# The last group of each layer as chunks of 128 consecutive edges in an edge convolution

**Trace summary.** One profiled execution on the slowest core, in us unless ns is written; L12 is line 12 of the kernel. 1 busy time (PEld: TensorE's weight loads), 2 busy tenths in 40 slices (PEclk: granted clock), 3 DMA queues, 4 the chain that ended last, 5 costly groups with the idle time before them and its releaser, 6 DMA issues.

```text
span 2127.2 us, 38152 instructions
## 1 busy us (share of the span) xinstructions
PE 1440.6 (68%) x6587; PEld 742.7 (35%) x6587; DVE 1281.8 (60%) x3305; ACT 1267.1 (60%) x2823; POOL 1565.9 (74%) x1662
## 2 busy tenths in 40 slices
PE   6850888766766676688888888688888888800000
PEld 2320445333333333344444444344444444400000
DVE  7990666333333333566666666466666666668777
ACT  7960555444444444455555555466666666678888
POOL 7777777777777776677777777577777777667776
PEclk9985999888888988899999999899999999955555
DMA  7859997333323332344444344255555555545555
GB/s 165 176 136 303 263 269 194 66 63 65 62 62 62 62 62 61 71 80 78 79 79 80 79 79 80 57 102 105 107 107 103 108 104 106 101 128 154 153 155 140
DMA packets 498184, 239.60 MB, mean 113 GB/s; under 512 B 346219, under 2 KB 467824, under 8 KB 498152
## 3 DMA queue, kind: packets, MB, share of 16 engines
q0 software_dynamic: 52704, 64.96, 18.6%
q1 hardware_dynamic: 284096, 88.07, 17.2%
q10 hardware_dynamic: 161352, 86.23, 15.1%
HBM read 142.62 MB, written 95.54 MB: 112 GB/s over the span
## 4 chain that ended last, share of the span: by engine, by line
POOL 44%; issue 25%; DMA 18%; PE 6%; DVE 3%; ACTq 2%; ACT 1%; SPq 1%; POOLq 1%; DVEq 0%
POOL rows L582 37%; DMA rows<-edge_rows,idx 9%; POOL paired_rows L605 5%; PE hidden_ps L767 3%; DMA idx<-start_of 3%; POOL rows L629 2%; DMA rows<-x_in,idx 1%; ACTq L879 1%; PE feat_ps L709 1%; DVE arena L1163 1%; DMA xi_rows<-rows 1%; DMA idx<-dst_row 1%; ACT arena L847 1%; DVE arena L1183 1%; ACTq L884 1%
## 5 line engine op out<-in xcount | busy, mean ns | idle before, releaser
L582 POOL DMA_INDIRECT rows<-edge_rows,idx x784 | 740.6, 945 | 267.9 <-issue 225.5
L767 PE MATMUL hidden_ps<-arena,w_sb 128*128 128x512 f32 x1176 | 602.4, 636 | 36.8 <-ACT arena L847 26.2
L582 POOL DMA_INDIRECT rows<-node_table,idx x392 | 370.0, 944 | 119.5 <-issue 118.6
L855 ACT ACTIVATE arena<-value_ps,b_sb 64x256 f32<-64x256 f32 x588 | 275.8, 469 | 298.8 <-PE value_ps L735 287.5
L871 ACT ACTIVATE arena<-hidden_ps,b_sb 128x512 f32<-128x512 f32 x588 | 395.1, 686 | 85.9 <-PE hidden_ps L767 70.1
L709 PE MATMUL feat_ps<-ident,rows 128*128 128x128 f32 x1176 | 202.8, 298 | 329.3 <-DMA rows<-edge_rows,idx 126.2
L847 ACT ACTIVATE arena<-feat_ps 64x512 f32<-64x512 f32 (+1 forms) x294 | 174.4, 593 | 377.6 <-PE feat_ps L709 300.6
L735 PE MATMUL value_ps<-arena,w_sb 128*64 128x256 f32 x2352 | 345.1, 417 | 0.3 <-ACT arena L871 0.3
L1089 DVE TENSOR_TENSOR_SCAN arena<-arena,feat_ps 64x512 f32<-64x512 f32 (+1 forms) x196 | 250.4, 1278 | 156.4 <-PE feat_ps L709 151.9
L1117 DVE TENSOR_TENSOR_SCAN arena<-mask_ps,arena 65x512 f32<-65x512 f32 x196 | 250.6, 1278 | 141.0 <-ACT arena L855 137.9
L709 PEld LDWEIGHTS feat_ps<-ident,rows 128*128 128x128 f32 x1176 | 135.0, 148 | 559.7 <-issue 286.2
(11 more groups left out here) (113 smaller groups left out, 1217.8 us busy)
## 6 DMA issues: line engine op xcount, KB each, us to landing
edge_rows<-made_all ACTq DMA_DIRECT2D x392, 128.0 KB
rows<-edge_rows SPq DMA_DIRECT2D x196, 128.0 KB
rows<-edge_rows,idx POOLq DMA_INDIRECT x980
node_table<-arena ACTq DMA_DIRECT2D x7, 1848.0 KB, 20.4
arena<-x_in ACTq DMA_DIRECT2D x7, 1792.0 KB, 11.6
early<-x_in SPq DMA_DIRECT2D x28, 448.0 KB
next_rows<-early SPq DMA_DIRECT2D x28, 448.0 KB
rows<-x_in SPq DMA_DIRECT2D x98, 128.0 KB
```

Source lines behind the costliest of these rows:

```text
L582: pool.indirect_dma_start(out=places[:, t, :], out_offset=None, in_=table, in_offset=bass.IndirectOffsetOnAxis(ap=idx[k][:, t:t + 1], axis ...
L767: pe.matmul(hidden_ps[:, h, :], w1_sb[:, l, h * P:(h + 1) * P], feat[b][:, :], start=True, stop=True).then_inc(hidden_made, 1)
L855: last = act.activation(value[b][0:D, e * G // 2:(e + 1) * G // 2], value_ps[e * D:(e + 1) * D, :], ACT.Identity, bias=b2_sb[e * D:(e + 1) ...
```

**Timings so far.**

| what | us |
|---|---|
| median of 3 runs (2129.21 to 2132.11) | 2131.65 |
| the profiled execution's own time | 2128.92 |
| its span in the profile | 2127.2 |
| GpSimd busy | 1565.9 (74%) |
| TensorE busy | 1440.6 (68%) |
| VectorE busy | 1281.8 (60%) |
| ScalarE busy | 1267.1 (60%) |
| one gather of GpSimd with the pause behind it | 0.94 + 0.30 |
| end of layer 0: last gather issued, first gather of layer 1 | 840.95, 856.39 |
| end of layer 1: last gather issued, first gather of layer 2 | 1345.19, 1361.22 |
| end of layer 2: last gather issued, first gather of the last stage | 1849.40, 1868.75 |

**Task.**

```python
N = E = 50000; D = 64; L = 3          # edges sorted by dst
def _edge_conv(x, src, dst, w1, bb1, w2, bb2):
    xi = x[dst]
    xj = x[src]
    m = jnp.concatenate([xi, xj - xi], axis=-1)
    h = jax.nn.relu(m @ w1 + bb1) @ w2 + bb2          # 128 -> 256 -> 64
    agg = jax.ops.segment_sum(h, dst, num_segments=N)
    cnt = jax.ops.segment_sum(jnp.ones((dst.shape[0],), h.dtype), dst, num_segments=N)
    return agg / jnp.maximum(cnt, 1.0)[:, None]
y = x
for l in range(L):
    y = _edge_conv(y, src, dst, W1[l], b1[l], W2[l], b2[l])
    if l < L - 1:
        y = jax.nn.relu(y)
return _layernorm(x + y)
```

**Modification.**

`FULL` = 97 groups stay as they are. What is left, 336 edges, becomes `TAIL` = 3 chunks of 128 consecutive edges (the last has `LAST` = 80), and in layer 1, which ends with the first 512 edges, 4 chunks. A chunk is one gather of far rows and one step of the pipeline with 128 columns (or 80) in place of 512. Layers 0 and 2 now have 100 steps and layer 1 has 101, in place of 98. In layer 0 a chunk also gathers its near rows by `dst`.

The chunks need their lists with one edge per partition. Four strided loads bring the two ends of `dst` at the start (2x384 + 2x512 words), and other lists are turned through a small table in DRAM. At the start of layer 1 its first group, which takes the places found by layer 0's chunks, gets its list that way too.

```diff
+FULL = NG - 1
+TAIL = -(-(E - FULL * G) // P)
+LAST = E - FULL * G - (TAIL - 1) * P
+STEPS = (FULL + TAIL, FULL + T, FULL + TAIL)
...
 # SyncE, start
+            for a in range(2):
+                sp.dma_start(tail_dst[:, a, :], bass.AP(dst_line.tensor, 1 + FULL * G + a, [[1, P], [P, TAIL]]), allow_slow_non_contiguous=True)\
+                    .then_inc(chunk_line_in, 16)
+                sp.dma_start(head_dst[:, a, :], bass.AP(dst_line.tensor, 1 - a, [[1, P], [P, T]]), allow_slow_non_contiguous=True)\
+                    .then_inc(chunk_line_in, 16)
             sp.wait_ge(index_made, 1)
             sp.wait_ge(edges_in, 48)
+            sp.dma_start(tiled(turned_lists[0, :]), src_i[:, cols(FULL)]).then_inc(tail_src_stored, 16)
...
 # VectorE, start
+            dve.wait_ge(chunk_line_in, 16 * 4)
+            dve.tensor_tensor(tail_run_end[:, :], tail_dst[:, 0, :], tail_dst[:, 1, :], ALU.not_equal).then_inc(run_end_made, 1)
+            dve.tensor_tensor(head_run_end[:, :], head_dst[:, 0, :], head_dst[:, 1, :], ALU.not_equal).then_inc(run_end_made, 1)
...
 # ScalarE, start: the rows past the last edge are filled with zeros
+            for l in (0, L - 1):
+                act.dma_start(edge_rows[l][E:R, :].rearrange("(p a) d -> p (a d)", a=2),
+                              zeros16[0:(R - E) // 2, 0:4 * edge_rows[l].shape[1]].bitcast(F32)).then_inc(zero_row_in, 16)
...
 # SyncE, between layer 0 and layer 1
-                        sp.wait_ge(places_kept, NG)
+                        sp.wait_ge(places_kept, STEPS[0])
+                        sp.dma_start(in_chunks(turned_lists[2, :])[:, 0:TAIL], tail_end_of[:, :], allow_slow_non_contiguous=True).then_inc(tail_end_stored, 16)
...
+                    if l == 1:
+                        sp.wait_ge(tail_end_stored, 16)
+                        sp.dma_start(idx[0][0:TAIL * P // T, :], tiled(turned_lists[2, :])[0:TAIL * P // T, :]).then_inc(idx_loaded[0], 16)
...
 # GpSimd, a step of a layer
+                    if is_chunk(n):
+                        u = chunk(l, n)
+                        pool.wait_ge(turned, steps_before(l) + n - SLOTS + 1)
+                        if l == 0:
...
+                            gather_chunk(k, x, tail_dst[:, 0, u:u + 1], near_half(l, k))
...
+                        gather_chunk(k, table, (tail_src, head_end_of, tail_start_of)[l][:, u:u + 1], far_half(l, k))
+                        return
...
 # TensorE, a step
+                        if is_chunk(n):
+                            last = pe.transpose(feat_ps[k % 2][:, 0:P], rows[k][:, 0, 0:2 * D], ident[:, :])
...
-                            pe.matmul(hidden_ps[:, h, :], w1_sb[:, l, h * P:(h + 1) * P], feat[b][:, :],
+                            pe.matmul(hidden_ps[:, h, 0:span(l, n)], w1_sb[:, l, h * P:(h + 1) * P], feat[b][:, 0:span(l, n)],
...
 # ScalarE, a step (layer 2 stores the other half of a chunk's rows one step later, as before)
+                    if runs(l, g) and is_chunk(g):
+                        h = span(l, g)
+                        act.dma_start(edge_rows[l][chunk_row(l, g):chunk_row(l, g) + h, 0:D], made[s][0:h, 0:D]).then_inc(made_stored[s], 16)
...
 # VectorE, a step of layers 0 and 1
+                        dve.tensor_tensor_scan(along(l, sums[b][0:D + 1, 1:w + 1]), mask_ps[b][0:D + 1, 0:w],
+                                               along(l, value[b][0:D + 1, 0:w]), carry, ALU.mult, ALU.add).then_inc(summed, 1)
...
 # VectorE, a chunk's step of layer 2: two scans in place of one
+                            dve.tensor_tensor_scan(sums[b][0:D, 1:w + 1], mask_ps[b][0:D, 0:w], value[b][0:D, 0:w],
+                                                   sums[1 - b][0:D, w_last:w_last + 1], ALU.mult, ALU.add).then_inc(tail_summed, 1)
+                            dve.tensor_copy(sums[b][0:D, 0:1], sums[1 - b][0:D, w_last:w_last + 1]).then_inc(carried, 1)
...
+                            dve.scalar_tensor_tensor(value[1 - b][D:P, 0:w], mask_ps[b][0:D, 0:w], 0.0,
+                                                     sums[b][0:D, 0:w], ALU.is_equal, ALU.mult).then_inc(behind_made, 1)
+                        w, w_last = span(l, m - 1), span(l, m - 2)
+                        dve.tensor_tensor_scan(sums[b][D:P, 1:w + 1], mask_ps[b][D:P, 0:w], value[b][D:P, 0:w],
+                                               sums[1 - b][D:P, w_last:w_last + 1], ALU.mult, ALU.add).then_inc(summed, 1)
```

More of the change, by code:

```diff
@@ L77, with full_uses, uses, uses_before @@
 SHARE = (OH_ROUNDS - 1) // PIECES
-def uses(k):
-    return -(-(NG - k) // SLOTS)
+def full_uses(k, count=FULL):
+    return -(-(count - k) // SLOTS)
 def early_uses():
     return EARLY // SLOTS
-def behind_uses(k):
-    return sum(1 for m in range(1, NG + 1) if m % SLOTS == k)
+def uses(l, k):
+    return full_uses(k, STEPS[l])
+def uses_before(l, k):
+    return sum(uses(j, k) for j in range(l))
+def steps_before(l):
+    return sum(STEPS[:l])
+def behind_uses(k):
+    return sum(1 for m in range(1, STEPS[L - 1] + 1) if m % SLOTS == k)
+def gathers_of_tail(l, k, before=STEPS[1]):
+    return sum(2 if l == 0 else 1 for n in range(FULL, min(STEPS[l], before)) if n % SLOTS == k)
+def gathers_before(l, k):
+    return T * early_uses() + sum(T * full_uses(k) + gathers_of_tail(j, k) for j in range(l))
 def program(nc, x, src, dst, dst_next, dst_prev, dst_line, dst_line_back, w1, b1, w2, b2, out):
@@ L302, in program @@
         places_kept = sem("places_kept")
+        chunk_line_in = sem("chunk_line_in")
+        tail_src_stored = sem("tail_src_stored")
+        tail_src_in = sem("tail_src_in")
+        head_end_stored = sem("head_end_stored")
+        head_end_in = sem("head_end_in")
+        tail_end_stored = sem("tail_end_stored")
+        tail_summed = sem("tail_summed")
+        own_back = sem("own_back")
         feat_copied = sem("feat_copied")
@@ L342, in has_step, with runs, is_chunk, chunk @@
         def has_step(l, n):
-            return exists(n) or (l == L - 1 and isinstance(n, int) and n == NG)
+            return runs(l, n) or (l == L - 1 and isinstance(n, int) and n == STEPS[l])
+        def runs(l, n):
+            return not isinstance(n, int) or 0 <= n < STEPS[l]
+        def is_chunk(n):
+            return isinstance(n, int) and n >= FULL
+        def chunk(l, n):
+            return T - 1 - (n - FULL) if l == 1 else n - FULL
+        def chunk_row(l, n):
+            return (0 if l == 1 else FULL * G) + chunk(l, n) * P
         def over_groups(eng, step, lag=0, first=1, size=SLOTS, count=NG, peel=0):
@@ L361, in over_layer @@
             if l:
-                over_groups(eng, lambda i, k: step(i, k, False), lag=lag, first=first)
+                over_groups(eng, lambda i, k: step(i, k, False), lag=STEPS[l] - LOOPED + lag, first=first, count=LOOPED)
                 return
@@ L371, in over_layer, with gathered_by, indexes_before @@
                     step(n // SLOTS, n % SLOTS, None)
-            with eng.Fori(early_uses(), NG // SLOTS) as i:
+            with eng.Fori(early_uses(), LOOPED // SLOTS) as i:
                 for k in range(SLOTS):
                     step(i, k, True)
-            for n in range(NG // SLOTS * SLOTS, NG + lag):
+            for n in range(LOOPED, STEPS[l] + lag):
                 step(n // SLOTS, n % SLOTS, True)
-        def gathers_before(l, k):
-            return early_uses() + l * uses(k)
+        def gathered_by(l, i, k):
+            n = i * SLOTS + k
+            if is_chunk(n):
+                return gathers_before(l, k) + T * full_uses(k) + gathers_of_tail(l, k, n + 1)
+            return gathers_before(l, k) + T * (i + 1)
+        def indexes_before(l, k):
+            return early_uses() + l * full_uses(k)
         def nears_before(l, k):
-            return early_uses() + (l - 1) * uses(k) if l else 0
+            return early_uses() + uses_before(l, k) - uses(0, k) if l else 0
         def near_half(l, k):
@@ L399, in wait_alone, with span, back_span, mask_of @@
                 eng.sem_inc(passed[eng.engine], 1)
+        def span(l, n):
+            if not is_chunk(n):
+                return G
+            return LAST if l != 1 and n == STEPS[l] - 1 else P
+        def back_span(l, g):
+            if l == L - 1 and isinstance(g, int) and g > FULL:
+                return max(span(l, n) for n in (g - 1, g) if runs(l, n))
+            return span(l, g)
+        def mask_of(l, n):
+            return bass.ds(FULL * G + (n - FULL) * P, span(l, n)) if is_chunk(n) else bass.ds(n * G, G)
+        def mask_row(n):
+            return FULL if is_chunk(n) else n
+        def mask_cols(l, n):
+            return slice((n - FULL) * P, (n - FULL) * P + span(l, n)) if is_chunk(n) else slice(0, G)
         def slot_of(k, lag):
@@ L504, in load @@
                     n = i * SLOTS + k
-                    wait_alone(sp, turned, l * NG + n - SLOTS + 1)
+                    if is_chunk(n) and l == 0:
+                        return
```

(96 more changed lines are left out.)

174 lines of the change are left out of this document (111 added, 63 removed).

**Predicted.** GpSimd's gathers, one per 1.25 us, were taken to bound layers 1 and 2 and most of layer 0. Terms -1.25 - 3 + 1 + 2 + 4 = 2.75 us gave about 2134.4 us, range 2125 to 2145.

**After the run.** The kernel needs nearly the same time, 0.39% more.

| | before | after |
|---|---|---|
| median, 6 runs each | 2130.86 us (2128.63 to 2132.11) | 2138.26 us (2136.25 to 2140.85) |
| span of the profiled execution | 2127.2 us | 2135.7 us |

The ratio is 1.0039, with a 95% interval of 1.0028 to 1.005: slower by 0.4%, a small change that is clear of the noise (7.4 us between the medians, 8.5 between the two profiled spans). The page of the kernel after shows the span and the busy times, all close to before; the busy shares do not show where 8.5 us went.

What follows compares the result with a forecast made beforehand.

Steps and rivals of the forecast that it cites:

- no real change as the likeliest case: Whole kernel: about 2134.4 us, chance 0.43 for the same time, against 0.17 for faster and 0.40 for slower.
- The terms for the three pauses: GpSimd's pauses from a layer's last gather to the next first, 15.4, 16.0 and 19.4 us: -3, +1 and +2 us.
- the term for the start: Start of the kernel: VectorE waits for 1,792 single words and ScalarE issues two more DMAs; 4 us lost.
- The gathers: Last group of each layer on GpSimd: gathers go from 6, 4 and 4 to 6, 4 and 3, giving 1.25 us.
- The forecast's way to a much slower time: Start: single words hold up VectorE and the queue of indices by 12 us; the kernel ends near 2143 us.
- Layer 0 wins 3 us: End of layer 0: two gathers per chunk spread the chunks over 7.5 us, so about 3 us are won.
- Layers 1 and 2 lose 1 and 2 us: Layer 1: four 2 us steps give back the saving, 1 us slower; layer 2: two scans per step, two stores, 2 us lost.
- a chunk saves some 4 us of work at the end: Drain of layer 1: a chunk a quarter as wide saves some 4 us of products, value, scan and store.
- 5 us of earlier issue: Layer 1: the last gather of the full group ahead of the four chunk steps is issued 5 us earlier.

**Why the prediction was nearly right in the time, and wrong in its terms.**

The forecast was 2134.4 us, with 2125 to 2145 as its range and no real change as the likeliest case. Measured were 2138.26 us, a ratio of 1.0039 (1.0028 to 1.005): inside the range, and slower by little, but clear of the noise. That it came so close is luck in part. The terms for the three pauses (-3, +1 and +2 us, nothing in sum) were 10.6 us too low; the term for the start was 3.6 us too high, and 1.2 us came back between the pauses.

The main cause of the measured outcome is that GpSimd's pause between two layers, which was to shrink, grew by 3.56, 3.13 and 3.92 us. Behind layer 0 the cause is the list of places for layer 1's first group, stored as 384 single words in 9.21 us and read back; with the list left out the pause fell from 19.00 to 15.56 us, and the kernel took 2134.19 us. Behind layers 1 and 2 the larger part is the order in a chunk's step, where TensorE turns back the sums, and so waits for a scan, before the second product that the next scan needs; with the second product first the two pauses fell by 2.35 and 2.29 us, and the kernel took 2133.42 us (between the two kernels without the list the same edit gave 3.21 and 1.83 us). With both edits, the list left out and the second product first, it took 2129.96 us, 0.9998 of before (0.9988 to 1.0007).

- *The gathers: 6, 4 and 4 become 6, 4 and 3, worth 1.25 us.* Right: layer 2 is 1.26 us shorter from its first gather to its last.
- *Four us at the start, for 1,792 single words on VectorE's way and two more DMAs of ScalarE.* Wrong: 0.37 us reached the gathers, and VectorE never waited for the words. The forecast's way to a much slower time, the words holding up the start by 12 us, did not happen. The place where single words did cost was the other one, which got no price.
- *Layer 0 wins 3 us, part of it at risk in the list.* Wrong twice. The list was the path and cost 3.44 us of pause, of which 2.51 reached the second gather. Its single words also held up the rows of the last chunks: the loads that wait for these rows were issued at 859.17 us with the list and at 855.85 without. And with the list left out the pause was 15.56 us, against 15.44 before: nothing was won.
- *Layers 1 and 2 lose 1 and 2 us: a chunk saves some 4 us of work at the end but adds steps of 2 us.* Right in mechanism, too small: 3.13 and 3.92 us. For layer 1 its own figures, four steps of 2 us less 5 us of earlier issue less 4 us saved, come to 1 us won and not lost. Measured, the four steps took 9.88 us (2.5 each), the last group's gather was issued 4.99 us earlier, and the narrow end saved 1.8 us, from the last scan to the first gather (5.59 to 3.77). The rest of the 4 us is not there: the full group ahead goes through the first and second product and the scan at its full width, 10.50 us from its last gather to its scan, and the last group before took 10.44. What the forecast did not see in the diff is that chunks are ordinary steps, with the sums turned back first, where the steps behind the last group have the second product first; at 2.35 us that order, with the lower clock that came with its waits (a chunk's second product at up to 1.06 us for 0.62), is most of the 3.13. How much of it is the clock alone is not shown.
- *Why chunking wins nothing without the list and with the second product first.* The chunks come behind that chain of 10.5 us. The pauses are then still 16.08, 16.94 and 21.19 us, against 15.44, 16.03 and 19.35 before.

Still open: whether the rest, 0.6 to 1.8 us of each pause, is the steps' small instructions alone, the more so as the same code's pause differed by about 1 us between two profiled executions; and why a store of 384 words to DRAM lands in 9.2 us where a strided read of 512 lands in 2.7. Neither was tried by itself.

**What to carry to other kernels.**

Cutting the last piece of a pipeline finer shortens its end only if the piece ahead is already through; look for the last full piece's own chain first, and count the extra steps at their real period. When a piece of the drain becomes an ordinary step, it also takes on that step's order of work, and an order that costs nothing while transfers set the pace may be a serial chain at the end. A transposition by single words through DRAM is a latency to be placed well ahead of its use, not at a point where everything waits, and not ahead of other stores that are waited for.

**What was not expected of the hardware.**

The store of 384 single words from SBUF to DRAM took 9.2 us from issue to landing, both in the kernel after and in that with the second product first. Its 400 packets lay within half a microsecond; the landing came about 8 us behind them. What stood behind it was late as well: the near rows, whose loads wait for the last chunks' stores, were loaded from 859.17 us, and with the words left out from 855.85. By contrast the 1,792 words that the strided loads read at the start were there within 10.11 us of the kernel's begin and did not make VectorE wait. And a wait of TensorE in a drain came with a loss beyond its length: around the 1.76 us in which it waited for a scan the mean granted clock of 6 us was 0.78, a mean between the levels of 2.4 and 1.2 GHz, and a chunk's second product took up to 1.06 us there for 0.62 at the full clock. With the second product first the clock stayed at 1.00 in the same stretch. That the wait brought it down is not shown by itself.
